# Overflow rows gathered early into their own ring, one index a step, and the four partial sums loaded as their scatters land

### What does this kernel compute?

```python
h = _layernorm(x)                                    # 1024 rows x 256
scores = softmax(h @ gate_w.T)                       # 64 experts
topk_w, topk_ids = top_k(scores, 6)                  # 6 experts a row
topk_w = topk_w / (sum(topk_w) + EPS)
g, u = split(einsum('th,efh->tef', h, w_gate_up))    # 64 experts, 176 hidden
routed = einsum('tef,ehf->th', silu(g) * u * comb, w_down)
sg, su = split(h @ ws_gate_up.T)
shared = (silu(sg) * su) @ ws_down.T
out = x + routed + shared
```

### What does the change do?

The overflow rows get a ring of their own, XO, which reuses HX (free once the rows have been scattered to their slots). Eight gathers, for tiles 64 to 71, are issued in every other step from tile 48 on; a further one is issued behind the scatter of its step, if it will be read. VectorE makes the indices one a step instead of seven ahead of tile 48. At the end sums 2 and 3 are loaded whole, each as soon as its own last scatter has landed, then sums 0 and 1 in four pieces each; the adds are ordered 2+3, 0+2, 0+1.

```diff
-LOOK_X, LOOK_G, LOOK_R = XR - 1, 5, 3
+LOOK_X, LOOK_R = XR - 1, 3
+        XO = HX
...
+        def scattered(eng, T, j):
             eng.wait_ge(s_acc[j], (T + (NACC - 1 - j)) // NACC * 16)
+        def sums_whole(eng, j, landed):
+            eng.dma_start(SUM[j], sums_of(j)).then_inc(landed, 16)
...
+        def slot_rows(i, w, late):
+            return (XO if late or (isinstance(i, int) and i * U + w >= E) else XG)[:, w % XR, :]
...
-            sums_in(sp, T, 0, s_even)
-            sums_in(sp, T, 2, s_even)
+            scattered(sp, T, 2)
+            sums_whole(sp, 2, s_sum2)
+            scattered(sp, T, 0)
+            sums_in(sp, 0, s_sum0)
...
             def gather(i, w):
                 pool.wait_ge(s_xi, t + (w - E + 1))
-                ge(pool, s_act, t + (w - XR + 1))
+                if not isinstance(i, int):
+                    pool.wait_ge(s_act, t + (w - XR + 1))
-                pool.indirect_dma_start(XG[:, w % XR, :].bitcast(i32), None, xs.bitcast(i32),
+                pool.indirect_dma_start(XO[:, w % XR, :].bitcast(i32), None, xs.bitcast(i32),
...
-                if (isinstance(i, int) and t + u + LOOK_G >= E) or (not isinstance(i, int) and late):
-                    gather(i, u + LOOK_G)
+                if isinstance(i, int) and t + u >= E - U and u % 2 == 0:
+                    gather(E // U, u // 2)
...
                                     step(i, u)
+                                    with pool.If(i * U + (u + XR - LOOK_R) < T):
+                                        gather(i, u + XR)
...
-            sums_in(act, T, 1, s_odd)
-            sums_in(act, T, 3, s_odd)
+            scattered(act, T, 3)
+            sums_whole(act, 3, s_sum3)
+            scattered(act, T, 1)
+            sums_in(act, 1, s_sum1)
...
-                if late:
-                    overflow_index(i, u + LOOK_X)
+                if not isinstance(i, int) and late:
+                    overflow_index(i, u + XR)
...
-            for w in range(LOOK_X):
-                overflow_index(0, E + w)
             for u in range(U - 1):
                 step(E // U - 1, u)
+                if u < XR:
+                    overflow_index(0, E + u)
...
+            dve.wait_ge(s_sum2, 16)
+            dve.wait_ge(s_sum3, 16)
             for c in range(MC):
-                dve.wait_ge(s_even[c], 32)
-                even = tick(total(0, 2, c))
-            need(even)
+                n = tick(total(2, 3, c))
+            need(n)
             for c in range(MC):
-                dve.wait_ge(s_odd[c], 32)
-                link(total(1, 3, c))
+                dve.wait_ge(s_sum0[c], 16)
+                n = tick(total(0, 2, c))
+            need(n)
+            for c in range(MC):
+                dve.wait_ge(s_sum1[c], 16)
                 total(0, 1, c).then_inc(s_sum, 1)
```

More of the change, by code:

```diff
@@ L192, in program, with sums_of, sums_in @@
         s_fin, s_turn, s_xturn, s_sp = sem("s_fin"), sem("s_turn"), sem("s_xturn"), sem("s_sp")
-        s_even = [sem(f"s_even{c}") for c in range(MC)]
-        s_odd = [sem(f"s_odd{c}") for c in range(MC)]
-        s_sum = sem("s_sum")
+        s_sum0 = [sem(f"s_sum0_{c}") for c in range(MC)]
+        s_sum1 = [sem(f"s_sum1_{c}") for c in range(MC)]
+        s_sum2, s_sum3, s_sum = sem("s_sum2"), sem("s_sum3"), sem("s_sum")
         s_more = [sem(n) for n in ("more_sp", "more_pool", "more_act", "more_dve", "more_pe")]
         block = ctx.enter_context(nc.Block())
-        def sums_in(eng, T, j, landed):
+        def sums_of(j):
+            return acc[j][0:N, :].rearrange("(p r) d -> p (r d)", p=128)
+        def scattered(eng, T, j):
             eng.wait_ge(s_acc[j], (T + (NACC - 1 - j)) // NACC * 16)
-            src = acc[j][0:N, :].rearrange("(p r) d -> p (r d)", p=128)
+        def sums_whole(eng, j, landed):
+            eng.dma_start(SUM[j], sums_of(j)).then_inc(landed, 16)
+        def sums_in(eng, j, landed):
             for c in range(MC):
-                eng.dma_start(SUM[j][:, c * MW:(c + 1) * MW], src[:, c * MW:(c + 1) * MW]).then_inc(landed[c], 16)
+                eng.dma_start(SUM[j][:, c * MW:(c + 1) * MW], sums_of(j)[:, c * MW:(c + 1) * MW]).then_inc(landed[c], 16)
         def ge(eng, s, v):
@@ L419, in _ @@
                                     step(i, u)
+                                    with pool.If(i * U + (u + XR - LOOK_R) < T):
+                                        gather(i, u + XR)
                             pool.sem_inc(s_more[1])
                     pool.sem_inc(s_more[1])
-            more = pool.value_load(TT[0:1, 1:2], min_val=0, max_val=TILES - 1 - E)
             for g in range(XR):
-                pool.wait_ge(s_og[g], (more + (LOOK_G + XR - 1 - g)) // XR * 16)
+                pool.wait_ge(s_og[g], 16)
         @block.scalar
@@ L779, in _, with rows_to, hidden @@
                     list_tiles()
-            def rows_to(w, col):
+            def rows_to(w, col, src):
                 c = slice(col, col + 1) if isinstance(col, int) else bass.ds(col, 1)
-                v.scalar_tensor_tensor(IDR[:, w % U:w % U + 1], XG[:, w % XR, D:D + 1].bitcast(i32), VAL[:, c], DMP[:, c],
+                v.scalar_tensor_tensor(IDR[:, w % U:w % U + 1], src[:, D:D + 1].bitcast(i32), VAL[:, c], DMP[:, c],
                                        ALU.mult, ALU.add).then_inc(s_id, 1)
-                v.scalar_tensor_tensor(SHARE[:], XG[:, w % XR, D + 1:D + 1 + TOPK], IOE[:, c],
-                                       XG[:, w % XR, D + 1 + TOPK:D + 1 + 2 * TOPK], ALU.is_equal, ALU.mult,
+                v.scalar_tensor_tensor(SHARE[:], src[:, D + 1:D + 1 + TOPK], IOE[:, c],
+                                       src[:, D + 1 + TOPK:D + 1 + 2 * TOPK], ALU.is_equal, ALU.mult,
                                        accum_out=WT[:, w % 2:w % 2 + 1]).then_inc(s_share, 1)
-            def hidden(t, w):
+            def hidden(t, w, src):
                 dve.wait_ge(s_sg, t + (w + 1))
@@ L812, in step @@
                 ge(dve, s_acc[w % NACC], i * (16 * U // NACC) + 16 * ((w - U) // NACC + 1))
-                rows_to(w, col)
-                hidden(t, w)
-                if late:
-                    overflow_index(i, u + LOOK_X)
+                src = slot_rows(i, w, late and not isinstance(i, int))
+                rows_to(w, col, src)
+                hidden(t, w, src)
+                if not isinstance(i, int) and late:
+                    overflow_index(i, u + XR)
             late = False
             dve.wait_ge(s_g[0], 16)
-            rows_to(0, 0)
-            hidden(0, 0)
+            rows_to(0, 0, XG[:, 0, :])
+            hidden(0, 0, XG[:, 0, :])
             for u in range(U):
@@ L1039, in rows @@
                 for k in range(KD):
-                    last = tr(PS[:, w % 2, k * 128:(k + 1) * 128], XG[:, w % XR, k * 128:(k + 1) * 128], IDN)
+                    last = tr(PS[:, w % 2, k * 128:(k + 1) * 128], slot_rows(i, w, late)[:, k * 128:(k + 1) * 128], IDN)
                 last.then_inc(s_xr, 1)
```

### Where does the old version spend its time?

One profiled execution on the slowest core, in us unless ns is written; L12 is line 12 of the kernel. 1 busy time (PEld: TensorE's weight loads), 2 busy tenths in 40 slices (PEclk: granted clock), 3 DMA queues, 4 the chain that ended last, 5 costly groups with the idle time before them and its releaser, 6 DMA issues.

```text
span 325.8 us, 6047 instructions
## 1 busy us (share of the span) xinstructions
PE 271.9 (83%) x1276; PEld 197.2 (61%) x1276; DVE 160.4 (49%) x637; ACT 112.8 (35%) x305; POOL 185.0 (57%) x162
## 2 busy tenths in 40 slices
PE   6898767988897899999999999999779999886000
PEld 3585445766575477777777777777557776553000
DVE  2935984977755045544444444444334444343036
ACT  2524443332224134444443444344313443232000
POOL 8201387777877046656665665666615667878300
PEclk9999997999799999999999999999979999999555
DMA  6999999998334569999999999999969965454794
GB/s 194 372 427 430 394 367 391 389 393 308 128 119 139 150 171 327 316 320 336 327 327 339 317 331 307 337 342 317 329 156 249 330 105 79 89 85 89 186 347 165
DMA packets 48153, 88.14 MB, mean 271 GB/s; under 512 B 6636, under 2 KB 32317, under 8 KB 47093
## 3 DMA queue, kind: packets, MB, share of 16 engines
q1 hardware_dynamic: 24837, 59.34, 49.3%
q0 software_dynamic: 12912, 17.40, 27.5%
q10 hardware_dynamic: 10368, 11.01, 10.1%
HBM read 57.19 MB, written 30.54 MB: 269 GB/s over the span
## 4 chain that ended last, share of the span: by engine, by line
PE 53%; POOL 18%; issue 9%; DMA 8%; DVE 6%; ACTq 2%; DVEq 1%; ACT 1%; POOLq 1%; SPq 0%
PE PS L1044 23%; POOL x_slots L375 14%; PE PS L1066 9%; PE PS L1067 8%; PE PS L1040 4%; DMA XNT<-acc 2%; PE PS L1060 2%; PE PS L1061 2%; DMA X<-in_x 2%; DMA VXG<-x_slots,XIR 2%; DMA acc<-PT,IDR 1%; POOL RS L369 1%; POOL VXG L383 1%; PE PS L892 1%; DMA x_slots<-HX,SLOT 1%
## 5 line engine op out<-in xcount | busy, mean ns | idle before, releaser
L1044 PE MATMUL PS<-WA,XT 128*128 128x352 f32 x284 | 108.2, 464 | 0.7 <-ACT XT L526 0.7
L398 POOL DMA_INDIRECT acc<-PT,IDR x52 | 81.1, 1559 | 44.0 <-ACT PT L554 39.6
L804 DVE COPY ATT<-PS 128x256 f32<-128x256 f32 x70 | 29.7, 425 | 75.5 <-PE PS L1061 73.3
L375 POOL DMA_INDIRECT x_slots<-HX,SLOT x48 | 47.9, 998 | 17.5 <-issue 13.7
L1044 PEld LDWEIGHTS PS<-WA,XT 128*128 128x128 f32 x284 | 48.6, 191 | 4.7 <-issue 0.9
L532 ACT ACTIVATE SG<-PS 128x176 f32<-128x176 f32 x71 | 22.6, 318 | 73.8 <-PE PS L1044 73.8
L398 POOL DMA_INDIRECT out_rows<-PT,IDR x18 | 28.1, 1561 | 31.7 <-ACT PT L554 30.8
L1066 PE MATMUL PS<-WA,ATT 128*128 128x256 f32 x140 | 42.6, 386 | 4.0 <-DVE ATT L804 4.0
L1067 PE MATMUL PS<-WB,ATT 128*128 128x256 f32 x140 | 41.6, 379 | 0.0
L793 DVE SCALAR_TENSOR_TENSOR AC<-SG,WT,PS 128x176 f32<-128x176 f32 x71 | 28.2, 397 | 19.4 <-ACT SG L532 16.5
L1040 PEld LDWEIGHTS PS<-CST,VXG 128*128 128x128 f32 x146 | 19.9, 141 | 27.0 <-issue 10.3
(11 more groups left out here) (138 smaller groups left out, 327.7 us busy)
## 6 DMA issues: line engine op xcount, KB each, us to landing
WA<-in_wa SPq DMA_DIRECT2D x71, 480.0 KB
x_slots<-WA SPq DMA_DIRECT2D x1, 8704.0 KB, 29.4
VXG<-x_slots ACTq DMA_DIRECT2D x64, 136.0 KB, 4.9
WB<-in_wb SPq DMA_DIRECT2D x71, 48.0 KB
acc<-ZERO SPq DMA_DIRECT2D x2, 1152.0 KB, 19.6
CT<-in_ctxT SPq DMA_DIRECT2D x2, 512.0 KB, 6.0
X<-in_x SPq DMA_DIRECT2D x2, 512.0 KB, 6.2
out_rows<-X SPq DMA_DIRECT2D x8, 128.0 KB, 5.1
```

The source lines that it names most:

```text
L375: pool.indirect_dma_start(xs, bass.IndirectOffsetOnAxis(ap=SLOT[:, k, j:j + 1], axis=0), HX[:, k, :], None).then_inc(s_tsc, 16)
L398: pool.indirect_dma_start(acc[u % NACC], bass.IndirectOffsetOnAxis(ap=IDR[:, u:u + 1], axis=0), YS[:, u % YR, :], None, compute_op=ALU.add ...
L804: v.tensor_copy(ATT[:, u % 2, :, :], PS[:, 4 + u % 2, 0:256].rearrange("p (c n) -> p c n", c=2)).then_inc(s_atc, 1)
L1044: return mm(PS[:, 2 + w % 2, 0:SF], XT[:, w % 2, k, :], WA[:, w % R * WROW + k * SF:w % R * WROW + (k + 1) * SF], start=(k == 0), stop=(k ...
```

### How fast was the old version?

| what | before |
|---|---|
| median of 3 runs | 327.0 us |
| the profiled execution | 327.62 us, span 325.8 us |
| PE busy | 271.9 us (83%) |
| POOL busy | 185.0 us (57%) |
| DVE busy | 160.4 us (49%) |
| ACT busy | 112.8 us (35%) |
| scatters of results (L398) | 52 + 18, mean 1559 and 1561 ns |

### What was expected?

Two stretches, TensorE's wait for indices before tile 48 and GpSimd's steps from tile 59, and the tail bound the kernel. Savings of 5, 5.5 and 8 us sum to 18.5 off 327.0, rounded to 309 us; range 303.5 to 315.

### Did it help?

The kernel now needs 4.1% less time.

The changed kernel takes 313.97 us (median of 10 runs, 312.93 to 314.91) where the kernel before takes 327.23 us (10 runs, 325.66 to 328.88): ratio 0.9591, 95% interval 0.9564 to 0.9618, 13.3 us less. The profiled span is 311.4 us against 325.8.

The account below looks back on a forecast made before the run.

Parts of the forecast that it names:

- The indices: Before the step of tile 48: making one index a step instead of seven in a row saves 5 of 5.9 us.
- The gathers: From tile 59 to the last scatter: eight gathers moved to every other step from 48 give 29.6 for 35.2, 5.5 us saved.
- The tail: After the last scatter lands: with three sums loaded before it, near 10 us follow instead of 18.3, saving 8.
- The strongest rival of the forecast: Steps and tail: longer VectorE turns in 16 steps, held-back last scatters, late adds give 328 us; chances same 0.03, slower 0.02.

### Why was the prediction right in its direction and range, and where it missed?

The main cause of the measured 13.3 us lies ahead of the tail: from the scatter of tile 47 to that of tile 69 the kernel before took 68.5 us and the changed one 57.2, 11.3 us less. Two parts of the change share it about equally. With the run of indices alone put back the same stretch took 63.0 us, with the late gathers alone put back 62.6. The new tail, from the start of the last scatter (that of tile 69) to the end, gave the small rest: with the old one alone put back it was 23.9 us instead of 21.4. The split goes by one trace of each kernel; by the medians the three parts are worth some 8, 5.4 and 3.6 us, with intervals of 2 us and more to either side. The forecast was 309 us in a range of 303.5 to 315, and the 313.97 us measured lie near its upper end, since two of its three terms came as forecast and the third did not.

- **The indices, forecast to save 5 us.** Right. VectorE made seven in a row at about 0.73 us each, and TensorE stood 3.96 us for it. One a step fits into the time in which VectorE waits for TensorE anyhow. With eight in a row put back TensorE stood 4.67 us, and its granted clock, 1.00 before, was 0.54 in the 3.2 us behind the idle time, nearly all at 1.2 GHz in place of 2.4. The stall so costs more than its own length: 5.8 us of the stretch.
- **The gathers, forecast to save 5.5 us.** Right. A gather and a scatter in every step took GpSimd 3.20 us where TensorE needs 2.49. Spread over every other step from tile 48 on, two scatters and a gather take 5.07 us against 4.98, and the ring of eight results takes up what GpSimd falls behind: by tile 63 some 1.5 us (from ScalarE's copy at 271.48 to the scatter at 274.14 it is 2.7 us, 1.2 for tile 47), where under 1 was forecast. With the gathers alone put back 5.4 us came back. The steps with overflow tiles were given 2.7 us each and 1 us for entering the loop; from ScalarE's copies (271.48 for tile 63, 288.77 for tile 69) they took 17.3 us, 17.2 by the forecast.
- **The tail, forecast to save 8 us.** This is the term that was mis-sized. By the traces it saved 1.8 us, by putting the old tail back 2.5. The step that failed was that three sums would be loaded before the last scatter had landed, so that only one add and the last store would stand behind the last piece. Instead only sum 2 was down by then: the last scatter had landed at 294.5, sum 3 came at 297.2, and the pieces of sum 0, issued from 292.3 on, took 7.2 us each (median). Nothing was added until 10.85 us after the last scatter began; then all twelve adds ran back to back for 7.6 us, and 2.9 us of store followed.

Three things made up the difference. First, VectorE was still in its loop over overflow tiles: a jump back to its head, for a pass that does nothing, held its queue for 6.04 us while the sums loaded, and the first add came 3.7 us after sum 3 had landed. With the jump gone the tail was 2.8 us shorter, and the kernel took 311.57 us on a chip where the kernel before took 328.49. Second, ScalarE issued sum 3 only when it had left its own loop, at 291.47 us, after the last scatter had begun; with SyncE issuing it and the jump gone the first add came 6.05 us after the last scatter instead of 8.06 (0.7 us by the earlier issue, the rest by 5.2 us to landing in place of 6.5), and the tail was 17.0 us. Third, the loads are slow when 3 MB are issued within 5 us: the pieces of sum 1 needed 8.0 us from issue to landing, where some 3.5 were allowed for, and the 16 DMA engines were busy 0.99 of the time from 293.4 to 296 and 0.97 to 299.5. This one stays: with eight adds left out the last piece still came 14.4 us after the start of the last scatter, and the tail was 17.7 us, above the 15.1 that the forecast comes to (23.1 less 8).

The strongest rival of the forecast was 328 us, by an index a step that lengthens VectorE's turn, whole loads that hold back the last scatters, and chained adds that come late. It did not come about as a time: one index a step did not lengthen the steady steps of 2.49 us, and the adds came late but still inside what the old tail had taken. Its middle part is there in the traces. The scatter of tile 68, with the 1 MB of sum 2 on its way beside it, landed 5.0 us after its start, and 3.7 us in the kernel before and 3.8 with the old tail put back; so sum 0 was issued 1.2 to 1.3 us later. The last scatter was not held back (4.5 us, 4.8 in the kernel before), but it took 6.7 us where SyncE issued sum 3 right behind it.

Why the jump takes 6.04 us is not settled in full. It is not the branch as such: the second jump to the same place took 0.24 us. The Trainium skill ("Runtime: NRT & Kernel Launch", section "Instruction fetch mechanics") says that a taken branch to code outside the pages at hand fetches its target by DMA first; the two times go with that, while the packets of the instruction queues, three with the jump and two without it, do not single it out. The same jump took 3.8 us in the kernel before, with 181 GB/s on the DMA queues in that stretch, and 6.1 us with the old tail in the changed kernel. Whether the traffic makes the difference was not tried; no run had the jump on idle queues.

### What carries over to other kernels?

Work that a helper engine does in a block (indices, gathers) cost nothing here once it was dealt out one piece a step into idle time that the timeline shows, and it could be dealt out early because a ring took up a small lag; that was 11 of 13 us. Loading or adding earlier at the end helped only as far as each engine that issues or adds had left its loop by then: look at the queues of the engines after their last step, and give a loop with a run-time count a run-time bound, so that it does not jump back for passes that do nothing. A load's time to landing is to be taken from a stretch with the same bytes in flight.

### What did the runs show of the hardware that had not been expected?

- The first jump back in VectorE's queue cost 3.8 us in the kernel before and 5.7 to 6.4 us in the five others that have it, where more was loading; the second jump to the same place cost 0.24 us.
- The scatter of tile 68, which adds in HBM, landed 3.7 and 3.8 us after its start with no load of the sums beside it, and 5.0 us with one load of 1 MB on its way. The scatter of tile 69 took 6.7 us where such a load was issued right behind it, 4.5 in the changed kernel.
- Four pieces of 256 KB took 8.0 us each from issue to landing behind 2 MB of other sums, and 5.0 us when issued some 2 us later relative to the last scatter, with the load of 1 MB ahead of them issued 0.7 us earlier.
- Eight small index copies of 0.15 us cost 0.73 us each, nearly all of it in VectorE's queue, and the idle time that they made for TensorE was followed by a granted clock of 0.54 over 3.2 us.
